# One in three instead of one in two: how often a symmetric pass reads its transposed tile from memory

## The diff under test

A pair loads its "r" tile when its number leaves 1 on division by 3, and no longer when it is odd. So 40 of the 120 pairs take it and no longer 60; the other pairs turn tile "b" on TensorE. Everything that hangs on it (waits, the order of the ring) follows from the same list.

```diff
@@ -399,7 +399,7 @@
             u.turns, u.reads = turns, reads
             u.tile_b = len(tiles)
             tiles.append((u, "b"))
-            if not u.diag and pairs % 2 == 1:
+            if not u.diag and pairs % 3 == 1:
                 u.tile_r = len(tiles)
                 tiles.append((u, "r"))
                 reads += BPP
```

## What the kernel has to compute

```python
def _L0_gnn_ref(node_features, edge_features, adj, weight, bias):
    neighbor_node_features = adj @ node_features
    neighbor_edge_features = jnp.einsum('ij,ji->i', adj, edge_features)[:, None]
    support = jnp.concatenate((node_features, neighbor_node_features, neighbor_edge_features), axis=1)
    return support @ weight + bias

x = x + _L0_gnn_ref(_layernorm(x, axis=-1), adj, adj, L0_gnn_weight, L0_gnn_bias)
x = x + _L0_ffn_ref(_layernorm(x, axis=-1)[None], ...)[0]      # 8 experts, top 2
x = x + _L1_gnn_ref(_layernorm(x, axis=-1), adj, ...)          # second pass over adj
x = x + _L1_ffn_ref(_layernorm(x, axis=-1)[None], ...)[0]      # 8 experts, top 2
```

## Baseline

| | |
|---|---|
| time, median of 3 runs | 2723.52 us (2720.84 to 2725.23) |
| the profiled execution's own time | 2720.84 us |
| span of the profile | 2719.0 us |
| TensorE matmul busy | 2443.7 us (90%) |
| VectorE busy | 2460.9 us (91%) |
| ScalarE busy | 1546.8 us (57%) |
| GpSimd busy | 1528.7 us (56%) |
| read from HBM | 683.48 MB, 255 GB/s over the span |

### Profiler output for the unedited kernel

The page is one execution under the profiler, slowest core; times in us unless marked ns, Lnnn a source line. Parts: engine busy times, 40 slices in busy tenths (PEclk is TensorE's granted clock), DMA queues, the critical chain, the costliest instruction groups (busy, mean ns, idle before and its releaser), DMA issues. The chain is left out here.

```text
span 2719.0 us, 36983 instructions
## 1 busy us (share of the span) xinstructions
PE 2443.7 (90%) x10525; PEld 1803.3 (66%) x10525; DVE 2460.9 (91%) x4300; ACT 1546.8 (57%) x2082; POOL 1528.7 (56%) x943
## 2 busy tenths in 40 slices
PE   3999999999999995599966999999999999999997
PEld 2666666666666675566645777777777777777775
DVE  7999899999999989787888999998999999999987
ACT  3444444444444431277756767766666667677665
POOL 1999898997987763287854043333333333333335
PEclk9999999999999997599987999999999999999998
DMA  7999998999989951154534977777767676677741
GB/s 235 369 376 345 338 373 323 369 366 339 375 330 333 340 187 52 37 148 133 153 108 170 361 271 259 252 252 250 259 251 256 252 247 252 246 259 259 254 176 60
DMA packets 211657, 694.34 MB, mean 255 GB/s; under 512 B 15698, under 2 KB 119202, under 8 KB 138274
## 3 DMA queue, kind: packets, MB, share of 16 engines
q1 hardware_dynamic: 207362, 690.87, 70.5%
q10 hardware_dynamic: 4128, 1.61, 0.3%
HBM read 683.48 MB, written 8.95 MB: 255 GB/s over the span
## 5 line engine op out<-in xcount | busy, mean ns | idle before, releaser
L1395 POOL TENSOR_TENSOR h<-h,cb 128x512 f32<-128x512 f32 x256 | 431.2, 1687 | 814.2 <-ACT h L1343 635.5
L548 POOL TENSOR_TENSOR accP<-accP,prod 128x512 f32<-128x512 f32 x450 | 765.2, 1700 | 63.7 <-DVE e_rows L575 0.3
L1406 DVE TENSOR_TENSOR lo<-raw,hi 128x1024 fp32r<-128x1024 f32 x512 | 653.1, 1307 | 61.6 <-ACT hi L1337 52.6
L1337 ACT ACTIVATE hi<-raw 128x1024 fp32r<-128x1024 f32 x512 | 537.0, 1059 | 268.2 <-PE bank L1550 244.7
L484 ACT ACTIVATE hi<-raw 128x1024 fp32r<-128x1024 f32 x272 | 286.7, 1060 | 457.2 <-PE bank L648 398.2
L583 DVE TENSOR_TENSOR lo<-raw,hi 128x1024 fp32r<-128x1024 f32 x272 | 520.3, 1951 | 0.0
L654 PE MATMUL bank<-raw,g 128*128 128x512 f32 x960 | 435.7, 597 | 0.0
L1548 PE MATMUL bank<-hi,gH 128*128 128x512 f32 x1024 | 402.9, 393 | 11.3 <-DVE lo L1406 11.3
L1550 PE MATMUL bank<-hi,gL 128*128 128x512 f32 x1024 | 400.8, 391 | 0.0
L1549 PE MATMUL bank<-lo,gH 128*128 128x512 f32 x1024 | 400.6, 391 | 0.0
L575 DVE CUSTOM_DVE_ANT_0 prod<-bank,raw 128x512 f32<-128x512 f32 x544 | 342.8, 683 | 59.9 <-PE bank L618 36.5
(11 more groups left out here) (211 smaller groups left out, 3947.0 us busy)
## 6 DMA issues: line engine op xcount, KB each, us to landing
raw<-adj_tiles SPq DMA_DIRECT2D x512, 1024.0 KB, 6.0
cb<-c_dram SPq DMA_DIRECT2D x256, 256.0 KB, 5.3
raw<-adj_rows SPq DMA_DIRECT2D x60, 1024.0 KB, 7.5
bt<-x SPq DMA_DIRECT2D x16, 256.0 KB, 2.8
xb_dram<-xn SPq DMA_DIRECT2D x16, 256.0 KB, 2.3
nb<-xb_dram SPq DMA_DIRECT2D x16, 256.0 KB, 5.2
out<-oT SPq DMA_DIRECT2D x16, 256.0 KB, 2.5
stage<-w ACTq DMA_DIRECT2D x2, 512.0 KB, 15.9
```

The costliest lines, as they stand in the source:

```text
L548: nc.gpsimd.tensor_tensor(acc, old, prod[:, u.n % 2, m * W:(m + 1) * W], ALU.add).then_inc(acc_step, 1)
L1337: nc.scalar.activation(hi3[:, (2 * t + h) % 4, :], raw3[:, t % RING3, h * HALF:(h + 1) * HALF], ACT.Copy).then_inc(hi3_done, 1)
L1395: nc.gpsimd.tensor_tensor(h1[:, s % 4, :], h1[:, s % 4, :], cb1[:, (s // 2) % 4, :], ALU.mult).then_inc(scaled3, 1)
L1406: nc.vector.tensor_tensor(lo3[:, slot, :], raw3[:, t % RING3, h * HALF:(h + 1) * HALF], hi3[:, slot, :].bitcast(F32), ALU.subtract).then_i ...
```

## Forecast, written ahead of the run

The prediction took TensorE to bound the first stage: 20 units cost 35 to 38 us more, less 3 us given back, a sum of +33 us on 2723.5, about 2756.5 us. It predicted 2757 us, range 2746 to 2765.

## Timing with the edit

Run time went up by 0.75%.

The changed kernel takes 2741.35 us (2740.67 to 2750.26) against 2723.52 us (2719.58 to 2726.54), the medians of five runs each: 17.8 us more, a ratio of 1.0075 with an interval of [1.0056, 1.0094]. The profiled execution took 2737.6 us.

The account below looks back on a forecast made before the run.

Parts of the forecast that it names:

- The cause of the slowdown: First stage: TensorE bounds it and loads queue behind buffers; 20 units go back to turning their tile on TensorE.
- The price of a unit: First stage, TensorE: 16 added transposes cost each of 20 units 1.77 to 1.91 us more, 35 to 38 us together.
- the give-back: First stage: fewer loads and early waits return part of TensorE's 8.8 us idle time, counted as 3 us.
- Later stages are not touched: Stages after the first, which runs to about 985 us: no change in time was counted for them.
- The other side: First stage: loads set the pace, TensorE's busy time hides stalls; perhaps 25 us less, to 2698 us; chance of faster 0.04.

## Review

### Why the prediction had the direction right and the size wrong

**The cause of the slowdown was named rightly.** The forecast said that TensorE bounds the first stage, that the 20 loads saved lie off its path, and that 20 more units would each pay for 16 transposes. With the 20 loads and 80 copies gone but almost none of the added transposes, the kernel took 2721.5 us against 2723.5 us: the loads are worth nothing that shows. With all 60 loads by rows gone, the stage ended 68.4 us later than in the changed kernel, 1.71 us for each of 40 further units. So the kernel is slower because TensorE, which has no slack in that stage, does 320 more transposes.

**The price of a unit was right within 0.2 us a unit.** It was put at 1.77 to 1.91 us, 35 to 38 us for 20. From the first of 16 transposes to the next matmul the median distance is 1.74 us, 34.8 us for 20, a little under the low end. The 1.91 us that the timeline records for a row of 16 also covers the tail of the last transpose, which overlaps the matmul behind it.

**The step that failed is the give-back.** The forecast saw that TensorE idled 8.8 us in 816 (136 to 952 us) and counted on 3 us of it. In truth nearly all came back: the idle time fell from 8.8 to 0.6 us in that stretch. The waits stood at the ends of three groups of units, and from the distances between matmuls there they are 9.4 us. Two of four dips of the granted clock to 1.2 GHz, at 1.7 us each, were gone too: 34.8 - 9.4 - 3.4 = 22.0 us, and the units took 21.8 us more in the trace. That the waits went is the change's doing; that two dips went is not shown to be, since their number changed from kernel to kernel without a tie to the waits.

**Why it came back: the forecast left GpSimd out.** It weighed VectorE, ScalarE and the loads beside TensorE. But GpSimd's four adds for a pair (of tiles (i, j) and (j, i)) took 7.34 us (103 adds in 188.93 us without a gap), and TensorE's average for a pair was 7.05 us. GpSimd held VectorE back through the two buffers of products (15 waits of up to 1.3 us, 17.9 us in all), TensorE caught up on VectorE over a group, and at the short diagonal units it stood still for VectorE's lo, the low half of a tile. With the change TensorE needs 7.34 us a pair, no less than GpSimd, so it no longer catches up. VectorE's own load does not explain it: with VectorE's products halved in both kernels the change still cost 17.8 us, and VectorE waited 97.3 us for GpSimd. With GpSimd's adds halved in both, TensorE's waits for lo were gone, the stage of the kernel before ended 10.5 us earlier, and the change cost 33.9 us in all and 36.0 us in the stage. Halving the adds also shortened VectorE's splits, 0.94 us a pair; but 1.05 us a pair less on VectorE, by the halved products, had left the waits in place, which points to GpSimd's own pace and not to the splits. A kernel with faster adds and unchanged splits was not run. Why the waits stood at three group ends, and hardly (0.2 us) at the one between, near 626 us, stays open.

**"Later stages are not touched" is true of the code, not of the time.** The forecast put this term at nothing (and the end of the first stage at about 985 us; it was 1001.3 us). The later stages took 6.2 us less in the changed kernel's profile than in that of before (1711.5 against 1717.7 us), and between 1713.6 and 1720.9 us in the profiles of the six other kernels, which have the same code there. This is why a stage that ended 23.0 us later gave only 16.8 us in the two profiles. Whether all of the difference is chance is open. The stage's 23.0 us on 2723.5 us would have been 2746.5 us, just inside the range of 2746 to 2765 us: that the time fell out of it took both steps, the give-back, some 10 us too small, and the 5 to 6 us behind the stage.

**The other side** was that the loads set the pace and the stage would fall by some 25 us. The kernel with the 20 loads gone and the added transposes left out took 2721.5 us, which rules that out.

### What to carry to other kernels

Before adding work to the engine that sets the pace, put the cost of one unit on every engine side by side, GpSimd too: here 7.05 us on TensorE stood beside 7.34 us on GpSimd, and the small waits of TensorE for VectorE (5.9 us) and of VectorE for GpSimd (17.9 us) were the sign of it. Work added to the faster one of two close engines first fills the waits: here 20 units cost 21.8 us in place of 34.8 us. Beyond that each unit costs its whole price (1.71 us for each of 40 more). An engine whose timeline is one row without a gap over a whole group, as GpSimd's was here, can be a limit, even where few waits name it.

### What the runs showed of the hardware

VectorE's lo split of 128x1024 took 1962 ns on average beside GpSimd's full adds, and 1493 ns when these were halved (136 to 952 us, kernel before and the one with halved adds):

```profile
L583 DVE TENSOR_TENSOR lo<-raw,hi 128x1024 fp32r<-128x1024 f32 x233 | 448.2, 1962 | 0.0
```

```profile
L584 DVE TENSOR_TENSOR lo<-raw,hi 128x1024 fp32r<-128x1024 f32 x234 | 340.3, 1493 | 0.9 <-ACT hi L484 0.9
```

The Trainium skill, "SBUF — State Buffer", section "Who interferes with whom", says that a VectorE instruction with two inputs in SBUF contends with a GpSimd instruction that reads SBUF; the two numbers agree with it. So the half of GpSimd's adds that was taken away had cost VectorE some 0.47 us a split, besides holding back its buffers.

Sixteen transposes of 128x128 in float32 in a row cost TensorE 1.74 us, 0.11 us each, although a single one is recorded with 273 ns in the median. The Trainium skill, "TensorE: Matmul & The Clock Gate", section "Part 4: PE-mode transpose", gives about 275 ns for one transpose of 128x128 in bfloat16 in a kernel; the record in float32 agrees, but what a row of them costs is read from the distance to the next matmul.

The dips of the clock were not tied to the waits for lo: the kernel before with GpSimd's adds halved had no such wait and still four dips in the stage, the changed kernel with its adds halved had four too, and the changed kernel with VectorE's products halved had none. At the dip near 871 us, for one, TensorE had not waited: 16 matmuls of one column stood just ahead of it (from 867.61 us), and matmuls of 512 columns followed from 869.42 us. At 1.7 us each they move a stage by some us from one variant to the next.
